# Turning and top product of the polynomial layer moved into the message layer; loops written out

**Trace summary.** One profiled execution on the slowest core, in us unless ns is written; L12 is line 12 of the kernel. 1 busy time (PEld: TensorE's weight loads), 2 busy tenths in 40 slices (PEclk: granted clock), 3 DMA queues, 4 the chain that ended last, 5 costly groups with the idle time before them and its releaser, 6 DMA issues. The chain is left out here.

```text
span 1590.4 us, 44044 instructions
## 1 busy us (share of the span) xinstructions
PE 1401.7 (88%) x16795; PEld 1294.6 (81%) x16795; DVE 1216.0 (76%) x3563; ACT 613.6 (39%) x1141; POOL 45.3 (3%) x84
## 2 busy tenths in 40 slices
PE   1845388889988999999999889699999999999997
PEld 0534366679976888888888769699999999999997
DVE  6899888855457888888888778478678678677776
ACT  0279599941026777777777632300000000000000
POOL 2111100000000000000000000000000000000000
PEclk9989799989998999999999989699999999999998
DMA  1000045430015544543323240000000000000000
GB/s 28 2 0 0 3 138 166 143 105 19 2 42 136 158 131 126 156 121 115 94 76 112 61 120 2 6 2 2 2 2 2 2 2 2 2 2 2 2 7 18
DMA packets 36899, 83.94 MB, mean 53 GB/s; under 512 B 22813, under 2 KB 23845, under 8 KB 36751
## 3 DMA queue, kind: packets, MB, share of 16 engines
q1 hardware_dynamic: 33617, 81.46, 18.2%
q10 hardware_dynamic: 2880, 0.37, 0.2%
q0 software_dynamic: 256, 0.15, 0.1%
HBM read 60.76 MB, written 21.14 MB: 51 GB/s over the span
## 5 line engine op out<-in xcount | busy, mean ns | idle before, releaser
L1907 PE MATMUL L_psA<-L_parts,mat 125*128 125x192 bf16 x6250 | 522.1, 247 | 6.5 <-issue 6.5
L1907 PEld LDWEIGHTS L_psA<-L_parts,mat 125*128 125x128 bf16 x6250 | 519.8, 98 | 8.4 <-issue 7.0
L1808 ACT COPY L_wk<-L_Wk 128x64 f32 (+1 forms) x10 | 2.0, 243 | 395.3 <-PE L_psA L1907 395.3
L1246 PEld LDWEIGHTS L_ps_pre<-L_drow,mat 128*128 128x128 bf16 x2250 | 128.8, 98 | 30.3 <-issue 1.1
L1977 DVE TENSOR_REDUCE L_sumr<-L_psA 125x64 f32<-125x192 f32 x225 | 80.5, 358 | 75.6 <-PE L_psA L1907 74.7
L1246 PE MATMUL L_ps_pre<-L_drow,mat 128*128 128x32 bf16 (+3 forms) x2250 | 133.2, 213 | 0.0
L695 PE MATMUL ps_count<-onehot 128*128 128x125 bf16 x1200 | 106.8, 218 | 17.0 <-DVE onehot L658 9.5
L1435 DVE TENSOR_TENSOR L_e<-L_e,mat 128x512 f32<-128x512 f32 x125 | 86.2, 690 | 40.4 <-ACT L_e L1333 40.4
L658 DVE TENSOR_TENSOR onehot<-iota_bf,codes 128x1024 bf16<-128x1024 bf16 x150 | 100.7, 688 | 17.6 <-PE ps_count L695 16.5
L896 PE MATMUL L_psA<-L_gparts,mat 125*128 125x192 bf16 x1250 | 109.3, 247 | 0.2 <-DVE L_sumr L1000 0.2
L695 PEld LDWEIGHTS ps_count<-onehot 128*128 128x128 bf16 x1200 | 86.8, 98 | 25.1 <-DVE onehot L658 15.8
(11 more groups left out here) (318 smaller groups left out, 2280.9 us busy)
## 6 DMA issues: line engine op xcount, KB each, us to landing
L_drow<-rows_d SPq DMA_DIRECT2D x25, 728.0 KB
mat<-m_d SPq DMA_DIRECT2D x25, 684.2 KB
mat<-rows_d SPq DMA_DIRECT2D x25, 640.0 KB, 4.3
m_d<-panel SPq DMA_DIRECT2D x13, 684.2 KB
m_d<-xb SPq DMA_DIRECT2D x12, 684.2 KB
L_drow<-rows_d SPq DMA_DIRECT2D x25, 84.5 KB
mat<-m_d SPq DMA_DIRECT2D x25, 79.4 KB
m_d<-panel SPq DMA_DIRECT2D x13, 79.4 KB
```

The source lines that it names most:

```text
L1246: last = nc.tensor.matmul(ps_pre[bank][:, to:to + n], w, drow[k][:, of:of + n], start=False, stop=(r == 2 and cc == pieces[-1][0]))
L1907: last = nc.tensor.matmul(ps[:, 0:3 * D], t.mat[0:B, kb, b * B:b * B + P], parts[src][:, kb].rearrange("p r d -> p (r d)"), start=(kb == 0 ...
```

**Timings so far.**

| | before |
|---|---|
| median of 3 runs | 1587.53 us (1587.08 to 1592.3) |
| profiled execution, its own time | 1592.29 us |
| its span in the profile | 1590.4 us |
| busy share of the span | PE 88%, PEld 81%, DVE 76%, ACT 39%, POOL 3% |
| table stage (first to last instruction) | 176.0 to 193.4 us |
| first layer's norm, its two passes over all rows on DVE | 459.81 to 463.71 us |
| end of the last spread in the message layer, first matmul of the first term | 994.5 us, 1029.4 us |
| TensorE's idle time at the returns of DVE's loop (chain of waits) | 2.07, 2.14, 2.29 us |

**Computes.**

```python
x = _layernorm(x + _L0_gnn_ref(...))   # two GCN layers: segment_sum(h[src], dst)
x = _layernorm(x + _L1_gnn_ref(...))   # edge network: silu(MLP(h[row], h[col], dist)), summed by row
x = _layernorm(x + _L2_gnn_ref(...))   # message layer: relu(h_x + h_mu + relu(agg @ W4.T))
x = _layernorm(x + _L3_gnn_ref(...))   # polynomial layer, K = 10:
    for k in range(K + 1):
        out = out + h_k @ W[k] * inv_f
        if k < K:
            h_k = -T * L_apply(h_k)     # L_apply(h) = h - segment_sum(norm * h[col], row)
            inv_f = inv_f / (k + 1)
```

**Change tried.** Five edits. In `edge_tables` GpSimd's two table copies go to ScalarE, with the two copies of `src1` and `dst1`; the copies into `over` come later; `minus` is gone. In `gcn_layers` the last norm goes by four chunks of blocks inside the last spreading. In `message_layer` the rows of x3 are grouped by seven (4, 4, 4, 4, 4, 3, 2 blocks); a group is turned on TensorE behind spread 8, 12, 16, 20 and 24, its product with the top weight comes one spread later, and ScalarE keeps and masks it; two groups come after the last spread. Buffers are shared (`t.second`, `t.x3T`, `t.masked`, `t.w_top`). In `polynomial_layer` the turning and the top product are gone and the parts are cut from `masked`, by ScalarE and DVE in turn; the first round takes its weights from `t.w_top`. The loops over terms on DVE and ScalarE are written out.

```diff
...
                 v = nc.vector
-                v.tensor_copy(over[:, 0:DUP * NB].rearrange("p (r b) -> p r b", b=NB), parts_of[:, 0, :, NB, :])
-                v.tensor_copy(over[:, DUP * NB:], parts_of[:, 1, 0, NB, :]).then_inc(overs, 1)
...
                     last = v.tensor_tensor(tile[p, :, to], tile[p, :, to], src[p, 0:NB, every(of)], ALU.add)
                 last.then_inc(packed, 1)
-                v.tensor_copy(by_col(t.src1[:]), field[0])
-                v.tensor_copy(by_col(t.dst1[:]), field[1])
-                v.tensor_scalar(by_col(minus[:]), w[0], 0.0, -1.0, ALU.is_lt, ALU.mult).then_inc(done, 1)
+                v.tensor_copy(over[:, 0:DUP * NB].rearrange("p (r b) -> p r b", b=NB), parts_of[:, 0, :, NB, :])
+                v.tensor_copy(over[:, DUP * NB:], parts_of[:, 1, 0, NB, :]).then_inc(overs, 1)
                 for r in range(3):
                     v.scalar_tensor_tensor(wv(r), w[0], 0.0, w[r], ALU.is_gt, ALU.mult)
-                dve.wait_ge(done, 1)
-                for r in range(3):
-                    v.tensor_tensor(wv(3 + r), by_col(minus[:]), w[r], ALU.mult)
...
-            @block.gpsimd
-            def _(pool):
-                for f in (3, 4):
-                    nc.gpsimd.tensor_copy(tab[:, f - 1], field[f]).then_inc(pool_tabbed, 1)
-                nc.gpsimd.memset(t.wparts[:, 6, :], 1.0)
+                    v.scalar_tensor_tensor(wv(3 + r), w[0], 0.0, w[r], ALU.is_lt, ALU.mult)
...
+                            pe.wait_ge(tabbed, f)
                             some = tab[:, f - 1, 5 * j:5 * j + 5, :].rearrange("p c b -> p (c b)")
...
-                for f in (1, 2):
+                for f in (1, 2, 3, 4):
...
+                nc.scalar.copy(by_col(t.src1[:]), field[0])
+                nc.scalar.copy(by_col(t.dst1[:]), field[1])
...
+        chunks = [slice(lo, hi) for lo, hi in ((0, 8), (8, 16), (16, 23), (23, NB))]
...
-                roots(nc, act, c, mv, std, var, root)
+                for i, blocks in enumerate(chunks):
+                    act.wait_ge(var, i + 1)
+                    nc.scalar.activation(std[:, blocks], mv[:, blocks, 1], ACT.Sqrt, bias=c.eps[0:B, :]
+                                         ).then_inc(root, 1)
...
+                ends = [blocks.stop - 1 for blocks in chunks]
+                def take_stats(b):
+                    S(nc.vector.bn_stats(bn[:, b, :], y[:, b, :]))
+                    S.wait()
+                    last = nc.vector.bn_aggr(mv[:, b, :], bn[:, b, :])
+                    if b in ends:
+                        last.then_inc(var, 1)
+                    else:
+                        S(last)
+                def scale_rows(i):
+                    blocks = chunks[i]
+                    some = [B, blocks.stop - blocks.start, D]
+                    dve.wait_ge(var, i + 1)
+                    S(nc.vector.tensor_tensor(y[:, blocks], y[:, blocks], mv[:, blocks, 0:1].broadcast_to(some),
+                                              ALU.subtract))
+                    dve.wait_ge(root, i + 1)
+                    S(nc.vector.reciprocal(rstd[:, blocks], std[:, blocks]))
+                    S.wait()
+                    nc.vector.tensor_tensor(t.xb[:, blocks], y[:, blocks], rstd[:, blocks].unsqueeze(2).broadcast_to(
+                        some), ALU.mult).then_inc(xb, 1)
                 for b in range(NB):
                     k = b % 2
                     dve.wait_ge(sums, NB + b + 1)
...
-                        S(nc.vector.bn_aggr(mv[:, b - 2, :], bn[:, b - 2, :]))
+                        take_stats(b - 1)
+                    if b >= 2 and b - 2 in ends:
+                        scale_rows(ends.index(b - 2))
                 dve.wait_ge(y2, NB)
-                normalize(nc, dve, S, y, bn, mv, std, rstd, t.xb, var, root, NB - 1, NB - 2
-                          ).then_inc(xb, 1)
+                take_stats(NB - 1)
+                scale_rows(len(chunks) - 1)
...
+        base = t.masked
...
-        chunks = [slice(lo, hi) for lo, hi in ((0, 6), (6, 12), (12, 18), (18, 23), (23, NB))]
+        chunks = t.row_groups
...
+                def take_root(i):
+                    blocks = chunks[i]
                     act.wait_ge(var, i + 1)
                     nc.scalar.activation(std[:, blocks], mv[:, blocks, 1], ACT.Sqrt, bias=c.eps[0:B, :]
                                          ).then_inc(root, 1)
+                def set_x3(i):
+                    blocks = chunks[i]
                     act.wait_ge(centred, i + 1)
                     for b in range(blocks.start, blocks.stop):
                         last = nc.scalar.mul(t.xb[:, b, :], t.xa[:, b, :], rstd[:, b:b + 1])
                     last.then_inc(x3_set, 1)
                     act.wait_ge(x3_set, i + 1)
                     for b in range(blocks.start, blocks.stop):
-                        nc.scalar.mul(t.xa[:, b, :], t.xb[:, b, :], t.scale[:, b:b + 1])
+                        last = nc.scalar.mul(t.xa[:, b, :], t.xb[:, b, :], t.scale[:, b:b + 1])
+                    last.then_inc(x3_scaled, 1)
+                def keep_x3(i):
+                    lo, n = chunks[i].start, chunks[i].stop - chunks[i].start
+                    act.wait_ge(x3_turned, i + 1)
+                    nc.scalar.copy(t.x3T[0:D, lo * B:(lo + n) * B].rearrange("p (b n) -> p b n", n=B),
+                                   psM[i % 2][0:D, 0:n * P].rearrange("p (b n) -> p b n", n=P)[:, :, 0:B]
+                                   ).then_inc(x3t, 1)
+                def keep_y(i):
+                    act.wait_ge(y_ps, i + 1)
+                    nc.scalar.copy(t.xa[:, chunks[i], :], y_of(i)).then_inc(y_kept, 1)
+                def mask_y(i):
+                    for k, b in enumerate(range(chunks[i].start, chunks[i].stop)):
+                        last = nc.scalar.mul(t.masked[:, b, :], y_of(i)[:, k, :], t.some[:, b:b + 1])
+                    last.then_inc(y_masked, 1)
+                for i in range(len(chunks)):
+                    take_root(i)
+                    if i:
+                        keep_y(i - 1)
+                    set_x3(i)
+                    if i:
+                        mask_y(i - 1)
+                    keep_x3(i)
+                keep_y(len(chunks) - 1)
+                mask_y(len(chunks) - 1)
...
+                def turn_x3(i):
+                    pe.wait_ge(x3_scaled, i + 1)
+                    if i >= 2:
+                        pe.wait_ge(x3t, i - 1)
+                    for k, b in enumerate(range(chunks[i].start, chunks[i].stop)):
+                        last = nc.tensor.transpose(psM[i % 2][0:D, k * P:k * P + B], t.xa[:, b, :], c.ident[0:B, 0:B])
+                    last.then_inc(x3_turned, 1)
+                def top_product(i):
+                    pe.wait_ge(x3t, i + 1)
+                    if i == 0:
+                        pe.wait_ge(x3_clear, 1)
+                        pe.wait_ge(w_top_set, 1)
+                    if i >= 2:
+                        pe.wait_ge(y_kept, i - 1)
+                        pe.wait_ge(y_masked, i - 1)
+                    for k, b in enumerate(range(chunks[i].start, chunks[i].stop)):
+                        last = nc.tensor.matmul(psZ[i % 2][0:B, k * D:(k + 1) * D], t.x3T[:, b * B:(b + 1) * B],
+                                                w_top[:, 2 * D:3 * D], start=True, stop=True)
+                    last.then_inc(y_ps, 1)
+                turned_after = {4 * i + 8: i for i in range(5)}
                 for b in range(NB):
                     if b >= 2:
                         pe.wait_ge(kept, b - 1)
                     spread(pe, nc, t.mat, b, parts, psT[b % 2]).then_inc(sums, 1)
+                    if b in turned_after:
+                        turn_x3(turned_after[b])
+                    if b - 1 in turned_after:
+                        top_product(turned_after[b - 1])
+                top_product(4)
+                for i in range(5, len(chunks)):
+                    turn_x3(i)
+                    top_product(i)
             @block.vector
             def _(dve):
...
+                    if b == NB - 1:
+                        take_stats(b - 1)
+                        centre(len(chunks) - 2)
+                    dve.wait_ge(sums, b + 1)
...
-                    if b >= 2 and b - 2 in ends:
+                    if b >= 2 and b - 2 in ends[:-2]:
                         centre(ends.index(b - 2))
...
+                for g in range(len(groups) + 1):
+                    if g < len(groups):
+                        nc.scalar.copy(parts[0][:, groups[g], 0, :], masked[:, groups[g], :]).then_inc(high_done, 1)
+                    if g >= 1:
+                        act.wait_ge(cut, g)
+                        nc.scalar.copy(parts[0][:, groups[g - 1], 1, :], masked[:, groups[g - 1], :]
+                                       ).then_inc(mid_done, 1)
...
+                    if it:
+                        pe.wait_ge(wk_staged, it)
+                    both = wk[:] if it else t.w_top[:, 0:2 * D]
...
```

(88 more changed lines are left out.)

72 lines of the change are left out of this document (13 added, 59 removed).

**After the run.** Run time went down by 1.2%.

| | before | after |
|---|---|---|
| median, first chip (4 runs each) | 1587.8 us (1587.08 to 1592.3) | 1569.38 us (1567.81 to 1573.38) |
| ratio, 95% interval | | 0.9882 [0.9855, 0.9909] |
| median, another chip | 1592.63 us (9 runs) | 1567.49 us (5 runs) |
| ratio there, 95% interval | | 0.985 [0.9826, 0.9874] |
| span of the profiled execution | 1590.4 us | 1568.0 us |

The change gains 18.4 us on the first chip and 25.1 us on the second. The profiled execution of before was the slowest of its four, so the two profiles differ by 22.4 us.

A forecast was written before the change was run, and what follows sets the result against it. The prediction took waits between stages, not TensorE's work, to bound the kernel where the change touches it. Terms 12, seam 8, tables 4 and norm 1.4 sum to 25 us less, 1562 us, range 1552 to 1575.

The forecast's parts named there:

- The terms: DVE's loop over the polynomial's terms: pauses at three returns make TensorE wait; writing the terms out gives 3 x (2.1 + 1.8) = 12 us.
- The seam: Between message and polynomial layer: turning and top product moved between the spreads start the first term 27 us after the old spread's end, not 35: 8 us.
- The tables: Table stage: DVE's two small copies, slow beside GpSimd's, take 0.5 us together; the stage ends about 4 us earlier.
- The norm: First layer's normalizing by chunks: two passes of 1.82 us shrink to nine blocks, about 1.4 us gained.

**Why the forecast held, and what was wrong in it.**

The forecast was 25 us less, 1562 us. Measured were 18.4 us less (1569.38 us) on the chip of the first comparison and 25.1 us less on a second one. The main cause of the gain is the polynomial's terms, 550.35 us before and 538.07 after, because TensorE no longer stands still at the start of a round; the tables (5 us), the seam between the layers (5 us) and the first layer's norm (2 us) give the rest, less some 2 us by which other stages were longer in the new profile. That one comparison gives the forecast's 25 us almost exactly is partly luck: the seam gave 3 us less than forecast, tables and norm 1.5 us more, and the two comparisons are 7 us apart.

**The terms: the size held, the cause did not.** The forecast was 3 x (2.1 + 1.8) = 12 us for writing out DVE's loop, and the trace shows 12.3. The size came right because it was read off the loss itself: TensorE's three standstills (2.07, 2.14 and 2.29 us) and the slower matmuls behind each (105.0 us for a pair of terms instead of 103.2); whatever removes the standstills gives this back. But the forecast took the loop's return itself for the cost. With the loop put back into the changed kernel the terms still took 538.41 us, and the time was 1569.45 us. With the loop kept in the old kernel and four idle one-column memsets ahead of it, the time fell from 1592.69 to 1580.25 us. In every other kernel measured here, with the loop or without it, the terms took 538.1 to 538.5 us. What the runs show to count is how long DVE pauses at the return before its two copies. In the kernel before, DVE ended its first round at 1134.8 us and TensorE its products at 1138.3 us, so 3.6 us cover the pause; at the three returns it was 5.19, 5.26 and 5.42 us, and the copies came too late.

```profile
1132.94 5.40 PE L1893 MATMUL L_psX<-L_wk,L_x3T 128*125 128x128 f32 x48
1134.54 0.23 DVE L1990 TENSOR_TENSOR L_parts<-dense,L_parts 125x64 bf16<-125x64 f32 x1
...
1252.67 0.36 DVE L1965 COPY src<-L_psA 125x64 f32<-125x64 f32 x2 [5.26 <-issue]
...
1365.54 0.36 DVE L1965 COPY src<-L_psA 125x64 f32<-125x64 f32 x2 [5.42 <-issue]
```

In the seven other kernels with the loop they come after 2.7 to 3.1 us, in time. Why the pause was longer in one kernel stays open. Four instructions that only move the code are enough to shorten it, and the instruction queue moves 50 to 54 packets in the kernels with the loop and 38 in those with the terms written out, which points to DVE loading its code again at a return. But it moves 53 in the kernel before and 53 with the loop put back, where nothing is lost, so the count doesn't tell the long pause from the short one; and moving the loop of the changed kernel by three and by fifteen instructions brought no loss back. On the loading of code the Trainium skill says, on its page "Runtime: NRT & Kernel Launch", section "Instruction fetch mechanics", that code comes in blocks, and that a taken branch to a block that isn't held waits for it; a pause at every return agrees, which came in one piece in the old kernel and in two (2.79 and 2.05 us, the copies between them) with the new tables alone. The size of a block was shown by no run here.

**The seam: the path was right, one wait was missed.** The forecast was 27 us from the old end of the spreads to the first term; it is 58.98 + 19.95 - 52.25 = 26.7 us, so these stretches give 8.3 us, where 8 were forecast. But 3.3 us go ahead of the spreads, so the seam gave 5.0 us. 2.0 of the 3.3 are GpSimd's clearing of spare rows, 2.70 us beside DVE's cast of 256 columns, which took 2.29 us instead of 0.29. The clearing is part of the change, and the forecast's sum has no term for it. With the clearing left out the wait went from 4.53 to 2.53 us, and from the last product to the first term 1.4 us were gained; the kernel took 1567.08 us beside 1569.45 us for one that had it (and the loop) on the same chip, a difference within the spread of the runs. The Trainium skill's page "SBUF — State Buffer", section "SBUF: two separate sides", tells that GpSimd shares a pair of ports with DVE's instructions in a two-port mode, and with those of two SBUF inputs only where GpSimd reads SBUF, and that who comes second waits for the whole instruction. The trace agrees: the cast began 0.55 us behind the memset and ended 0.14 us behind its end, while a TENSOR_TENSOR of two SBUF inputs beside an equal memset kept its 0.42 us; that the cast ran in a two-port mode is not shown by itself. The other 1.3 us lie in the message layer's turning and products, where eight of the first products took 2.07 us instead of 1.45, the half clock lasting a little longer. This part need not be the change's: the old code, too, shows 24.8 and 26.4 us for this stage in different runs, and the new seam beside the old tables and norm took 24.8 us there.

**The tables: 5.0 us instead of 4.** That GpSimd's copies held DVE's was right: with two of the table copies back on GpSimd, DVE's six copies of 150 columns took 3.10 us instead of 1.90, the stage was 2.4 us longer, and the kernel took 1572.64 us against 1567.49. The forecast had two small copies at 0.5 us together instead of 3.5, and they took 0.44; the rest of the stage gave 1.9 us where 1 was forecast.

**The norm: 1.9 us instead of 1.4**, the pause behind the first layer went from 5.76 to 3.82 us, alone (3.83 us) as in the full change.

**Why one comparison gave 18 and the other 25.** Of the 6.7 us between them 4.8 lie in the old kernel (1587.8 and 1592.63 us) and 1.9 in the new. The old kernel's time goes with TensorE's clock: of its nine runs on the chip of the second comparison the fastest, 1586.02 us, had a mean granted clock of 0.964 and the slowest, 1596.61 us, one of 0.957. Why the chips differ is not shown. The sum was made from one execution of the old kernel that was its slowest of four, and a stage can differ between executions of one kernel: the first layer of the changed kernel took 122.78 us in one profile and 119.95 in another; the granted clock of the 8 us in which they part was 0.52 in one (1.2 GHz nearly throughout) and 0.91 in the other (mostly 2.4 GHz), behind the same 4.0 us of idle time. The counting stage, the message layer's products and the start of the spreads vary likewise by 1 to 2 us each between kernels whose code is the same there. A sum of rows from one profile holds no better than that.

**What to carry to other kernels.**

A pause that DVE takes at a loop's return costs what sticks out of the work that covers it. Before writing a loop out, put a few idle instructions ahead of it: if that alone gains as much, the return as such was not the cost, and other edits can bring or take the gain, so that parts tried singly need not add up. A GpSimd memset is not free where DVE is on the path: here it held a cast of DVE until it ended, though not DVE's two-input instructions. The rows that it cleared met weights that were zero, and leaving it out took 2.0 us off a wait of TensorE, of which 1.4 us arrived at the first term. When work is moved between stages, look at who hands to whom at the end: the last two groups went to and fro between ScalarE and TensorE, and a new order, with three maskings handed to DVE, took that tail from 12.0 to 7.5 us.

**What the runs showed of the hardware.**

Four memsets of one column, executed once, changed a kernel of 1592.69 us by 12.4 us. DVE's pause ahead of its copies at the return of a loop of two terms was 2.7 to 3.1 us in seven kernels and 5.19 to 5.42 us in one. Beside a GpSimd memset of 2.70 us a DVE cast of 256 columns took 2.29 us instead of 0.29, and a DVE TENSOR_TENSOR of 256 columns its usual 0.42 us. TensorE came back to full clock at different times in two executions of the same code, at a cost of up to 2.8 us in one stage.
